# The order of the table stores in SyncE's queue, in the two GAT passes of a five-layer graph network

**Profile.** One profiled execution on the slowest core, in us unless ns is written; L12 is line 12 of the kernel. 1 busy time (PEld: TensorE's weight loads), 2 busy tenths in 40 slices (PEclk: granted clock), 3 DMA queues, 4 the chain that ended last, 5 costly groups with the idle time before them and its releaser, 6 DMA issues. The chain is left out here.

```text
span 3026.3 us, 57383 instructions
## 1 busy us (share of the span) xinstructions
PE 2155.6 (71%) x15313; PEld 1861.1 (61%) x15313; DVE 1567.1 (52%) x4901; ACT 673.3 (22%) x2153; POOL 2070.2 (68%) x2142
## 2 busy tenths in 40 slices
PE   2777787747778776677777765777776647666767
PEld 2666666636666665566666655666676536556656
DVE  5444444434444445222212258777777467776775
ACT  3212222122122211222222222443434430000000
POOL 3777777467777775677777737777777157777772
PEclk7555555555555555555555566666666575555555
DMA  3222222122222221444444423443433045555552
GB/s 119 55 55 54 54 55 54 34 52 54 54 55 54 54 55 24 120 123 124 122 118 120 117 85 108 113 119 110 117 112 113 8 163 158 151 157 156 153 153 70
DMA packets 189880, 285.33 MB, mean 94 GB/s; under 512 B 78814, under 2 KB 117341, under 8 KB 189548
## 3 DMA queue, kind: packets, MB, share of 16 engines
q0 software_dynamic: 73216, 165.41, 21.4%
q1 hardware_dynamic: 101196, 96.69, 10.6%
q10 hardware_dynamic: 15392, 22.38, 2.3%
HBM read 245.88 MB, written 38.38 MB: 94 GB/s over the span
## 5 line engine op out<-in xcount | busy, mean ns | idle before, releaser
L678 POOL DMA_INDIRECT gathered_rows<-gather_table,src_index x2080 | 1992.9, 958 | 721.0 <-issue 616.1
L871 PE MATMUL bank<-one_hot,messages 128*128 128x42 f32 x3328 | 756.6, 404 | 27.9 <-DVE messages L1635 11.7
L871 PEld LDWEIGHTS bank<-one_hot,messages 128*128 128x128 f32 x3328 | 704.3, 313 | 73.0 <-DVE acc L1655 38.9
L875 PE MATMUL bank<-one_hot,weights_and_max 128*9 128x42 f32 x3328 | 291.4, 262 | 0.0
L1240 ACT ACTIVATE chunk_weights<-diff 64x129 f32<-64x129 f32 (+1 forms) x104 | 32.5, 312 | 1092.7 <-DVE diff L1781 1092.7
L887 PE MATMUL bank<-constants,scores 128*64 128x128 f32 (+1 forms) x104 | 42.3, 407 | 324.0 <-DVE scores L1692 209.9
L1704 DVE TENSOR_TENSOR scores_sum<-bank,gathered_rows 128x64 f32<-128x64 f32 x52 | 13.3, 256 | 467.8 <-DMA gathered_rows<-gather_table,src_index 463.1
L977 PEld LDWEIGHTS bank<-one_hot,gathered_rows 128*128 128x128 f32 x832 | 185.9, 328 | 113.3 <-issue 82.7
L1635 DVE TENSOR_TENSOR messages<-gathered_rows,bank 128x512 f32<-128x512 f32 x364 | 236.6, 674 | 26.1 <-ACT weights_and_max L1244 24.9
L977 PE MATMUL bank<-one_hot,gathered_rows 128*128 128x42 f32 x832 | 198.0, 418 | 72.7 <-DMA gathered_rows<-gather_table,src_index 66.2
L875 PEld LDWEIGHTS bank<-one_hot,weights_and_max 128*9 128x9 f32 x3328 | 210.0, 123 | 32.8
(11 more groups left out here) (218 smaller groups left out, 3109.9 us busy)
## 6 DMA issues: line engine op xcount, KB each, us to landing
gathered_rows<-gather_table,src_index POOLq DMA_INDIRECT x2080
one_hot<-one_hots_kept SPq DMA_DIRECT2D x52, 336.0 KB
edge_attr_ring<-in_edge_attr_dram SPq DMA_DIRECT2D x26, 512.0 KB, 3.7
one_hot_t<-one_hots_t_kept_bf SPq DMA_DIRECT2D x312, 42.0 KB
one_hots_t_kept<-edge_features ACTq DMA_DIRECT2D x104, 84.0 KB
one_hots_kept<-one_hot ACTq DMA_DIRECT2D x26, 336.0 KB, 2.5
one_hot_t<-in_edge_attr_t_dram SPq DMA_DIRECT2D x52, 128.0 KB, 2.8
edge_attr_ring<-in_edge_attr_t_dram SPq DMA_DIRECT2D x52, 128.0 KB, 2.7
```

What stands on the lines that cost most here:

```text
L678: g.indirect_dma_start(vring[:, par * GT + k, 0:ROWF[q]], None, gtab[q][:, :], bass.IndirectOffsetOnAxis(ap=idx_all[:, gr * GT + k:gr * GT ...
L871: mm(sums_of(path, u, j, ZR)[0], msg[:, u % 2, j, :], ones[j], start=j == 0 or path is WIDE, stop=j == QT - 1 or path is WIDE)
L875: last = mm(sums_of(path, u, j, ZR)[1], wm[:, gr.par, k, :], ones[j], start=j == 0 or path is WIDE, stop=j == QT - 1 or path is WIDE)
```

**Starting point.**

- median of three runs: 3033.7 us (3030.38 to 3036.88)
- profiled execution: 3028.11 us, span 3026.3 us
- TensorE busy (matmul): 2155.6 us, 71%
- GpSimd busy: 2070.2 us, 68%
- VectorE busy: 1567.1 us, 52%
- ScalarE busy: 673.3 us, 22%
- granted TensorE clock, mean: 0.55
- gathers (L678): 2080, mean 958 ns, 1992.9 us busy

**Reference program.**

```python
def _gat_conv(x, W, a_src, a_dst, bias, src, dst, n_nodes):
    H, C = a_src.shape
    h = (x @ W).reshape(n_nodes, H, C)
    alpha_s = jnp.sum(h * a_src, axis=-1)
    alpha_d = jnp.sum(h * a_dst, axis=-1)
    e = jax.nn.leaky_relu(alpha_s[src] + alpha_d[dst], NEG_SLOPE)
    m = jax.ops.segment_max(e, dst, num_segments=n_nodes)
    e = jnp.exp(e - m[dst])
    z = jax.ops.segment_sum(e, dst, num_segments=n_nodes)
    alpha = e / (z[dst] + 1e-16)
    msg = alpha[:, :, None] * h[src]
    out = jax.ops.segment_sum(msg, dst, num_segments=n_nodes)
    return out.reshape(n_nodes, H * C) + bias
```

**Modification.** In the GAT passes the queue issues all nine stores of the gather table first. The store of the first half of the split rows, which stood behind the fourth of them with its wait for VectorE, now stands behind the ninth. The same transfers are made, with the same waits and the same sizes.

```diff
                             i0, i1 = part(q, t)[0], part(q, t)[-1] + 1
                             sp.wait_ge(tab_made.sem, tab_made.at(q, t + 1))
                             store(rows_in_dram(gtab[q], i0, i1), hrow[:, i0:i1, 0:ROWF[q]])
-                            if i1 == SPLIT:
-                                sp.wait_ge(win_split.sem, win_split.at(q, 1))
-                                store_windows(rows_in_dram(wtab[q], 0, SPLIT), wsplit[:, 0:SPLIT, :])
+                        sp.wait_ge(win_split.sem, win_split.at(q, 1))
+                        store_windows(rows_in_dram(wtab[q], 0, SPLIT), wsplit[:, 0:SPLIT, :])
                         sp.wait_ge(win_split.sem, win_split.at(q, 2))
                         store_windows(rows_in_dram(wtab[q], SPLIT, NI), wsplit[:, SPLIT:NI, :])
                         return
```

**Outcome.** About level: a run takes 0.2% less time than it did.

| | before | after |
|---|---|---|
| median of 11 runs | 3033.25 us (3030.38 to 3036.88) | 3027.28 us (3023.64 to 3032.08) |
| profiled execution / span | 3028.11 / 3026.3 us | 3023.64 / 3021.8 us |
| GpSimd busy | 2070.2 us | 2074.3 us |
| granted TensorE clock, mean | 0.550 | 0.549 |

The ratio is 0.998, with a 95% interval of 0.9972 to 0.9988: 6.0 us faster, and between 3.6 and 8.5 us by the interval (0.0012 and 0.0028 of 3033.25). The code after is one line shorter, so each line number behind the diff is one lower than before.

What follows compares the result with a forecast made beforehand. The prediction took TensorE's first window product to open the GAT2 pass, shifting it 1.9 us earlier, with 0 for GAT1: 3033.7 - 1.9 = 3031.8 us, between 3026.5 and 3036.5.

Steps and rivals of the forecast that it cites:

- Where the queue stood: GAT2 start: SyncE's queue issues four gather-table stores by 625.34 us, waits for VectorE's split, issues five from 634.62 to 637.29.
- What opens the group: GAT2 pass: TensorE's first window product opens the group; near 642.0, 1.9 us earlier, it shifts the pass by about that.
- The lag of the last store: GAT2 start: first gather 3.75 us after last gather-table store's issue; same lag kept, gathers start near 638.7, 2.3 us earlier.
- The first pass: GAT1 start: five stores already issued about as made, 37.28 to 39.99; VectorE still at penalties at 51.32; term 0.
- The way to the slower side: Both passes: earlier gathers share DMA engines with window stores, delaying first window loads about 3.75 us; about 3041 us, chance 0.04.
- The range: Whole kernel: 3026.5 to 3036.5 us; chances 0.08 faster by over 0.2%, 0.88 within 0.2%, 0.04 slower by over 0.2%.

**Why the prediction held in its direction and range, and fell short in its size.**

**The cause of the gain.** The kernel became faster because the five last stores of the gather table no longer stand behind a wait for VectorE in SyncE's queue at the start of GAT2, so that GpSimd's gathers, which pace that pass, begin earlier. The time went from 3033.25 to 3027.28 us (ratio 0.998, 0.9972 to 0.9988). With the wait alone put back behind the fourth store, and the new order of transfers kept, it was 3031.79 us, and its ratio of 0.9997 (0.9987 to 1.0006) is no different from before.

**Where the queue stood: right.** The prediction said that SyncE's queue stands from 625.34 us until VectorE has split the first half of the window rows, and that the data is ready before the queue. The queue's waits show 8.9 us for VectorE before the change; after it the two waits for the split, behind the table, last 1.0 us together. The last store was issued 0.72 us behind the last copy (633.37 against 632.65 us), about the 0.65 us that the prediction gave it. The Trainium skill, "DMA: Bandwidth & Descriptors", section on the anatomy of one DMA (written of GpSimd's path), says that DMA engines do not wait on semaphores and that a wait happens on the issuing sequencer before dispatch. The trace agrees: between 627 and 636 us the DMA engines were busy 0.06 of the time before, with finished rows at hand, and 0.37 after.

**What opens the group: wrong.** The prediction took the first window product of TensorE (the first product on rows of the second table) as what opens the GAT2 pass, and carried only its 1.9 us into the sum. The pass waits for the gathers. The first scores on VectorE come 21.3 us after the first gather (between 21.28 and 21.41 us in six profiled kernels), which is about the time of the 16 gathers of a group, one every 1.25 us. In the changed kernel that is 18.5 us after the first window product. With the window loads held back until the first window product came 2.0 us later than before the change, the kernel took 3027.51 us and kept the gain. With the gathers held back, and the window product 3.9 us earlier than before, it took 3032.12 us and lost it (its gathers began 2.9 us later than before the change, and why its median is not longer by as much stays open). The clue stood in the kernel before: its first scores waited 25.05 us for gathered rows, and all 26 groups of the pass waited for them, 244.2 us in all. GpSimd itself, once begun, waited in 415 of its 416 gathers for nothing but its own 0.3 us of issue. The waits of the kernel before between 640 and 1190 us (who waited, for whom, us in total, times, longest):

```profile
DVE scores_sum L1704 <- DMA gathered_rows<-gather_table,src_index: 244.2, 26, 25.1
...
POOL gathered_rows L678 <- issue: 126.5, 415, 0.3
```

The instruction of the first scores over both GAT passes, from the page after:

```profile
L1703 DVE TENSOR_TENSOR scores_sum<-bank,gathered_rows 128x64 f32<-128x64 f32 x52 | 13.3, 256 | 464.9 <-DMA gathered_rows<-gather_table,src_index 460.2
```

VectorE was busy 13.3 us there and idle 464.9 us ahead of it, 460.2 of them for the gathers. The lead won at the start of GAT2's pass was kept: 5.2 us at the first scores were 4.7 at the last.

**The lag of the last store: mis-sized.** The prediction kept 3.75 us from the issue of the last table store to the first gather. That is the lag behind five stores let go at once, from 634.62 to 637.29 us. When each store went as its part was made, the lag was 2.5 us (633.37 to 635.90 us; 2.52 with the new order in GAT2 alone, 2.47 with the window loads held back). With the wait alone put back it was 3.99 us (636.95 to 640.94). The five carry 858 KB (four of 198 and one of 66), and the engines moved 149 GB/s from 634.6 to 641 us, so by that rate, as an estimate, they needed 5.8 us of transfer (858/149). Without the wait the stores are spread over the time of ScalarE's copies. So the gathers start 3.4 us earlier against the last copy (3.25 in place of 6.69 us), where the prediction had 2.3.

**The rest of the size.** In the two profiles the gathers start 5.14 us apart. Of these, 3.44 are the difference against the last copy; the other 1.70 are a last copy that ended earlier (632.65 against 634.35). That part came with a clock that is not known to be the change's: the granted clock between 622 and 632 us was 0.68 in the kernel before and 1.00, the level of 2.4 GHz, in the changed one (between 616 and 622 us it was the other way about, 1.00 against 0.59), and among the kernels that all have the new order in GAT2 and no wait in it the copy ended anywhere between 632.65 and 636.41 us. An early copy helps only without the wait. Before, the stores go out at the end of the split, and that came 6.0 us after the start of GpSimd's first memset in all six profiles; the memset waits for a product of TensorE, so a higher clock moves the split too, but here by 0.33 us only (634.19 to 633.86). The rows thus account for 3.4 us where copy and split end together, as they did within 0.2 us in all profiles but the changed kernel's, and for 1.4 us more (a copy 1.70 us earlier, less the 0.33 of the split) in a run like the changed one's. The timed interval, 3.6 to 8.5 us, includes 4.8 but not quite 3.4; the median of 6.0 lies above both, and what fills the difference is not known.

**The first pass: right, within what can be resolved.** The prediction gave the same change in GAT1 nothing, since VectorE is still busy with the edge penalties there. With the change in GAT2 alone the kernel took 3028.5 us (ratio 0.9989, 0.998 to 0.9998), 1.2 us from the full change, with intervals that overlap; the first gather of GAT1 was no later (43.55 against 43.84 us), and GAT1's last coefficients were made between 605.17 and 606.17 us in all six profiles, under either order. The prediction's reason holds for the first group of GAT1: it is the only one of the 52 groups of both passes whose scores did not wait for the gathers.

**The way to the slower side: did not happen.** It was that gathers that start earlier would hold up the window stores, now all behind the table, and with them the first window loads. The first window load went out at 636.99 in place of 641.73 us, and with the window loads held back by a wait of their own, to 643.99 us, the kernel lost nothing.

**The range: kept with luck.** The forecast of 3031.8 us lay 4.5 us above the result, whose 3027.28 us lie only 0.8 us inside the lower end of the range, 3026.5. The direction followed from the queue, which the prediction had right; the size did not follow from its working, and the chance of 0.88 for a change within 0.2% was too sure: the measured one sits at that bound. A sum with the gathers' 3.4 us in place of the window product's 1.9 would have given 3033.7 - 3.4 = 3030.3 us, still above the median.

**What to carry to other kernels.**

In this kernel a wait inside the queue held all that stood behind it, also what had long been ready. Where one queue feeds two consumers, put first what the slower consumer needs, and the part that waits for a busy engine last. To find what paces a stage, look for the instruction whose wait ends last in its first group and in every later one, and not for the one that runs first. And a lag read behind a burst is not the lag of a store that goes as its data is made: here it was 3.75 to 3.99 us against 2.5, for the same last store.

**What else the runs showed.**

The split of the first half, which held the queue, took 5.0 us in GAT2 and 0.9 us in GAT1 (629.16 to 634.19, and 35.96 to 36.85), for the same four instructions on the same shapes. The timeline of the kernel before, in GAT2:

```profile
628.18 2.87 POOL L722 MEMSET acc<- 128x3328 f32 x1 [6.57 <-PE bank L1013]
...
629.16 1.93 DVE L1552 CAST window_parts<-node_rows 128x48 bf16<-128x48 f32 x1
...
630.99 2.91 POOL L723 MEMSET zacc<- 9x3328 f32 x1
631.13 0.21 DVE L1553 TENSOR_TENSOR window_rest<-node_rows,window_parts 128x48 f32<-128x48 f32 x1
...
631.37 2.57 DVE L1554 CAST window_parts<-window_rest 128x48 bf16<-128x48 f32 x1
...
633.98 0.21 DVE L1555 TENSOR_TENSOR window_parts<-window_rest,window_parts 128x48 bf16<-128x48 f32 x1
```

In GAT1, with no memset on GpSimd beside it, each of the two casts took 0.19 us. Here they took 1.93 and 2.57 us, and each ends as GpSimd's memset does (631.09 against 631.05, and 633.94 against 633.90), while the subtraction between them took its usual 0.21 us inside the second memset. The Trainium skill, "SBUF — State Buffer", section on the two separate sides, describes a shared pair of ports that VectorE, in a two-port mode, or GpSimd holds for a whole instruction, so that the other blocks fully; it names an operation with two SBUF inputs only against a GpSimd operation that reads SBUF. The trace agrees as far as it goes: the casts end with the memsets, which read nothing, and the subtraction, with its two SBUF inputs, was not held. Which mode the casts ran in, and that the memsets are the cause, no run here shows: the memsets were not moved.
